# Two attention blocks over four images a core: six tiles of each middle image turned by DMA, one of them halved on ScalarE, and the front's pieces and banks rearranged

## The edit

In the six middle images three tiles of the second half (4, 5, 6) are moved by DMA, where before it was two. Tile 4 is halved by ScalarE, in two copies that stand behind its work in slots 5 and 6; GpSimd halves the others. The transposes of a middle image's moved halves all use the first half of `ps_trans`, and the "v0" and "v1" of the front use its second half. From the third image on the front's pieces are made one slot sooner. VectorE makes the front's low parts, and the reciprocals of the sums, behind the maximum of the slot. The writing and spreading of the inverse sums is issued a slot later, and for image 0 by SyncE. In the last image the order of quarters, their banks and buffers are changed, and its first quarter is turned at the end of the step before. The order of writes and fetches on SyncE in the middle images stays.

```diff
--- before.py
+++ after.py
...
-FIRST_MOVED, MOVED, LAST_MOVED = (0, 2), (3, 2), (2, 0)
-LAST_ORDER = (0, 1, 4, 2, 5, 3, 6, 7)
+FIRST_MOVED, MOVED, LAST_MOVED = (0, 2), (3, 3), (2, 0)
+LAST_ORDER = (0, 1, 4, 2, 3, 5, 6, 7)
+TAIL_TURNS = {0: (4,), 1: (2,), 2: (3, 5), 3: (6,), 4: (7,)}
 LAST_STORES = (slice(0, HALF), slice(HALF, HALF + QUARTER), slice(HALF + QUARTER, N))
 PLANES = 4
 HALVE_PIECES = 4
+BY_SCALAR = (4,)
+HALVED_IN = {5: (4, 0), 6: (4, 1)}
 EXT = C + 2
...
 for _f in range(2, STEPS):
-    AT_END[_f - 1, 6] = (_f, "q0")
-    AT_END[_f - 1, 7] = (_f, "v0")
-    AT_END[_f, 0] = (_f, "q1")
-    AT_END[_f, 1] = (_f, "v1")
-    AT_END[_f, 2] = (_f, "v2")
+    for _i, _name in enumerate(("q0", "v0", "q1", "v1", "v2")):
+        _at = TILES * (_f - 1) + (6 if _f == 2 else 5) + _i
+        AT_END[_at // TILES, _at % TILES] = (_f, _name)
 def turn_in(a, slot):
...
     if a == 1:
         return (0, slot + 2) if slot < 6 else None
+    if a == STEPS:
+        return (a - 1, slot + 1) if slot < 7 else None
     return a - 1, slot
...
         front_emptied = sem("front_emptied")
         halves_ready = sem("halves_ready")
+        scalar_halves_ready = sem("scalar_halves_ready")
         halves_written = [sem(f"halves_written{i}") for i in range(PLANES)]
         moved_ready = [[sem(f"moved_ready{i}_{half}") for half in (0, 1)] for i in (0, 1)]
...
-        FRONT, OUT, TRANS = 0, 1, 2
+        FRONT, OUT, TRANS, TRANS_SECOND = 0, 1, 2, 3
         OPENING_BANK = {(0, "var"): OUT, (0, "q0"): OUT, (0, "v0"): TRANS, (0, "v1"): OUT, (1, "v0"): OUT, (1, "mean"):
                         OUT}
         def bank_number(f, name):
+            if f >= 2:
+                return TRANS_SECOND if name in ("v0", "v1") else FRONT
             return OPENING_BANK.get((f, name), FRONT)
         def bank(f, name):
-            return (ps_front, ps_out, ps_trans)[bank_number(f, name)][:, 0:HALF]
+            return (ps_front[:, :], ps_out[:, :], ps_trans[:, 0:HALF], ps_trans[:, HALF:N])[bank_number(f, name)]
         def emptied_before(f, name):
...
             if moved_in(b, quarter // 4):
-                at = quarter % 2 * HALF
+                at = 0 if 0 < b < STEPS - 1 else (quarter + b) % 2 * HALF
                 return ps_trans[:, at:at + 2 * P * (4 - moved_in(b, quarter // 4))]
             banks = [*ps_scores, ps_trans][(quarter - 4) % 3] if b == STEPS - 1 else ps_trans
             return banks[:, i * HALF:(i + 1) * HALF]
...
         def turned(b, quarter):
-            return (*probs_t, g[0])[quarter % 3] if b == STEPS - 1 else probs_t[quarter % 2]
+            return (g[0], *probs_t)[quarter % 3] if b == STEPS - 1 else probs_t[quarter % 2]
         def product_before_turned(b, quarter):
-            if b < STEPS - 1 or quarter < 2:
-                return turn(b, quarter) - 1
-            return turn(b, quarter) - 2
+            return turn(b, quarter) - (2 if b == STEPS - 1 else 1)
+        def out_bank(b, half):
+            return ps_front if (b, half) == (STEPS - 1, 0) else ps_out
+        def halved_by_scalar(b, tile):
+            return 0 < b < STEPS - 1 and tile in BY_SCALAR
+        def halved_before(b, tile, by_scalar):
+            return len([1 for c in range(b + 1) for t in moved_tiles(c) if (c, t) < (b, tile)
+                        and halved_by_scalar(c, t) == by_scalar])
         def moved_quarter(b, quarter):
...
             def write_halves(b, tile):
                 n = moved_tile(b, tile)
-                sp.wait_ge(halves_ready, HALVE_PIECES * (n + 1))
+                if halved_by_scalar(b, tile):
+                    sp.wait_ge(scalar_halves_ready, 2 * (halved_before(b, tile, True) + 1))
+                else:
+                    sp.wait_ge(halves_ready, HALVE_PIECES * (halved_before(b, tile, False) + 1))
                 sp.dma_start(planes[n], halves[n % PLANES][:, :, :]).then_inc(halves_written[n % PLANES], 16)
             def fetch_transposed(b, tile):
...
             write_halves(0, 4)
             write_halves(0, 5)
             fetch_transposed(0, 4)
+            write_inverses(sp, 0)
             fetch_transposed(0, 5)
+            spread_inverses(sp, 0)
             for b in range(1, STEPS):
                 tiles = moved_tiles(b)
                 for i, tile in enumerate(tiles):
...
                         gain_and_shift(a + 1, after.block)
                 def halve_if(tile):
-                    if now and tile in moved_tiles(a):
+                    if now and tile in moved_tiles(a) and not halved_by_scalar(a, tile):
                         halve(a, tile)
                 if a == 1:
...
                                bias=neg_max[parity][:, tile:tile + 1],
                                accum_out=row_sum[parity][:, tile:tile + 1]).then_inc(exp_done, 1)
+            def halve_plane(b, tile, h):
+                if tile in moved_tiles(b) and halved_by_scalar(b, tile):
+                    n = moved_tile(b, tile)
+                    if h == 0:
+                        act.wait_ge(exp_done, TILES * b + tile + 1)
+                        wait(act, halves_written[n % PLANES], 16 * (n // PLANES))
+                    act.activation(halves[n % PLANES][:, h, :], probs[b % 2][:, tile, :].bitcast(U16)
+                                   .rearrange("p (k h) -> p h k", h=2)[:, h, :], ACT.Copy) \
+                        .then_inc(scalar_halves_ready, 1)
             def opening(zero, one, two):
                 setup(0)
...
                 high("v2", 1)
                 exponentials(8, 1, 1, 0)
                 high_probs_half(0, 1, 1)
-                write_inverses(act, 0)
                 exponentials(9, 1, 1, 1)
                 high_probs_half(0, 2, 0)
                 high_probs_half(0, 2, 1)
                 exponentials(10, 1, 1, 2)
-                spread_inverses(act, 0)
                 high_probs_half(0, 3, 0)
                 high_probs_half(0, 3, 1)
                 high("q1", 1)
...
                     if turn_in(a, slot):
                         high_probs(*turn_in(a, slot))
+                    if (a, slot) == (STEPS - 1, TILES - 1):
+                        high_probs(STEPS - 1, 0)
                     if (a, slot) == (1, 7):
                         high("v0", 2)
                     if now:
                         exponentials(8 * a + slot, a, parity, slot)
-                    if now and a > 1 and slot == 0:
+                    if now and a > 1 and slot == 1:
                         write_inverses(act, a - 1)
-                    if now and a > 1 and slot == 2:
+                    if now and a > 1 and slot == 3:
                         spread_inverses(act, a - 1)
                     if after and slot - 3 - late(a) in (0, 1):
                         normalised_half(a + 1, after.source, slot - 3 - late(a))
+                    if now and slot in HALVED_IN:
+                        halve_plane(a, *HALVED_IN[slot])
             pipeline(opening, step)
...
                 else:
                     pe.wait_ge(hn_low_ready, 2 * f + (0 if name in ("q0", "v0") else 1))
                 wait(pe, front_emptied, emptied_before(f, name))
+                if (f, name) == (2, "v0"):
+                    pe.wait_ge(trans_emptied, emptied_before_quarter(1, 0))
                 hn_ = hn_split[f % 2]
                 if name in PIECES:
                     for tile in PIECES[name]:
...
                     pe.wait_ge(exp_done, 6 if (b, half) == (0, 0) else TILES * b + 4 * half + 4)
                 if b < STEPS - 1 or quarter > 5:
                     wait(pe, trans_emptied, emptied_before_quarter(b, 4) + i + 1 if (b, quarter) == (STEPS - 1, 7) else
-                         bank_emptied(b, quarter, i))
+                         bank_emptied(b, quarter, 1 - i if b == STEPS - 1 else i))
                 key = (2 * of_keys + i) * P
                 for j in range(4):
                     mm = pe.transpose(trans_bank(b, quarter, i)[:, j * P:(j + 1) * P],
...
                     return
                 if of_keys == 0:
                     pe.wait_ge(exp_done, TILES * b + 4 * half + 4)
-                pe.wait_ge(trans_emptied, bank_emptied(b, quarter, quarter % 2))
+                if (b, quarter) == (STEPS - 1, 0):
+                    pe.wait_ge(front_emptied, use(b, "v1") + 1)
+                pe.wait_ge(trans_emptied, bank_emptied(b, quarter, (quarter + (1 if 0 < b < STEPS - 1 else 0)) % 2))
                 bank_ = by_keys(trans_bank(b, quarter))
                 for k in range(2):
                     key = (2 * of_keys + k) * P
...
                 pe.wait_ge(trans_emptied, emptied_through(b, quarter))
                 for c, ps in enumerate(last_banks):
+                    if quarter == 4:
+                        pe.wait_ge(out_scaled, 2 * b + c)
                     for i in range(2):
                         key = 2 * (quarter % 4) + i
                         columns = slice(i * HALF + c * QUARTER, i * HALF + (c + 1) * QUARTER)
...
```

(34 more changed lines are left out.)

## The computation

```python
# x: (32, 128, 32, 32); block 0 with 32 groups, block 1 with 8; eps 1e-5
def block(x, gamma, beta, Wq, bq, Wk, bk, Wv, bv, Wo, bo):
    xn = group_norm(x) * gamma + beta            # (b, c, h, w)
    t = xn.reshape(b, c, h * w).transpose(0, 2, 1)
    q, k, v = t @ Wq.T + bq, t @ Wk.T + bk, t @ Wv.T + bv
    attn = softmax(einsum('bnc,bmc->bnm', q, k) * c ** -0.5)
    o = einsum('bnm,bmc->bnc', attn, v) @ Wo.T + bo
    return x + o.transpose(0, 2, 1).reshape(b, c, h, w)

def reference(x, ...):
    return block(block(x, ...L0), ...L1)
```

## The kernel as it stood

| what | value |
|---|---|
| time, median of 2 runs | 271.76 us (271.49 to 272.03) |
| the profiled execution's own time | 268.89 us |
| its span (core 4, the slowest) | 267.2 us |
| TensorE busy (PE) | 254.4 us, 95% |
| VectorE busy (DVE) | 227.3 us, 85% |
| ScalarE busy (ACT) | 176.1 us, 66% |
| GpSimd busy (POOL) | 171.8 us, 64% |
| DMA queue 1 (planes, images, results) | 41.04 MB, 66.5% of the 16 engines' span |
| tiles moved by DMA | 34, 512 KB each; a fetch lands 6.4 us after its issue (median) |

### Its profile

How to read it: one execution, slowest core, us unless ns; L and a number is a source line. 1 busy time by engine, 2 the same in 40 slices (tenths; PEclk the granted TensorE clock), 3 DMA queues, 4 the chain that set the end, 5 groups by cost and what they waited for, 6 DMA issues and landing times.

```text
span 267.2 us, 3992 instructions; the slowest of 8 cores (256.8 to 267.2 us)
## 1 busy us (share of the span) xinstructions
PE 254.4 (95%) x1281; PEld 211.5 (79%) x1281; DVE 227.3 (85%) x431; ACT 176.1 (66%) x316; POOL 171.8 (64%) x254
## 2 busy tenths in 40 slices
PE   7999999998899999999999999998799999998994
PEld 7978988876677888787787888786687888886884
DVE  2699996798899997999999999996789789877594
ACT  1358765755878866865778777973678577766350
POOL 4529371796899959993599949994699619010100
PEclk9999889999999988999999999999798899889999
DMA  5800699297569984999159996998978993940511
GB/s 152 242 2 1 189 201 248 62 235 196 93 212 211 287 166 134 274 259 195 37 209 206 259 174 136 273 163 198 156 267 211 238 224 128 268 106 9 166 44 39
DMA packets 80149, 45.88 MB, mean 172 GB/s; under 512 B 71808, under 2 KB 73600, under 8 KB 80128
## 3 DMA queue, kind: packets, MB, share of 16 engines
q1 hardware_dynamic: 78196, 41.04, 66.5%
q10 hardware_dynamic: 1932, 4.59, 5.6%
HBM read 6.82 MB, written 20.97 MB: 104 GB/s over the span
## 4 chain that ended last, share of the span: by engine, by line
PE 62%; DVE 20%; issue 7%; ACT 5%; DMA 2%; POOL 2%; ACTq 0%; SPq 0%; POOLq 0%; DVEq 0%
PE ps_out L961 8%; PE ps_out L963 7%; PE ps_out L962 7%; PE ps_scores L1045 7%; PE ps_scores L1046 7%; PE ps_scores L1048 7%; DVE ps_scores L1352 7%; DVE probs_t_low L1391 5%; PE ps_trans L1079 4%; PE ps_front L1006 3%; PE ps_scores L934 3%; ACT probs L860 3%; DMA probs<-planes 2%; PE ps_trans L1061 2%; POOL halves L656 1%
## 5 line engine op out<-in xcount | busy, mean ns | idle before, releaser
L656 POOL COPY halves<-probs 128x512 uint16<-128x512 uint16 x136 | 90.3, 711 | 6.1 <-ACT probs L860 6.0
L860 ACT ACTIVATE probs<-ps_scores,neg_max 128x1024 f32<-128x1024 f32 x62 | 69.3, 1117 | 36.8 <-DVE neg_max L1352 36.5
L1352 DVE CUSTOM_DVE_ANT_0 ps_scores<-ps_scores,row_term 128x1024 f32<-128x1024 f32 x62 | 76.0, 1226 | 8.9 <-PE ps_scores L1048 7.9
L961 PE MATMUL ps_out<-probs_t_high,v_high 128*128 128x512 f32 (+1 forms) x124 | 55.3, 446 | 6.1 <-DVE scaled L1411 4.4
L1391 DVE TENSOR_TENSOR probs_t_low<-probs,probs_t_high 128x512 fp32r<-128x512 f32 (+1 forms) x55 | 55.7, 1012 | 0.0
L1045 PE MATMUL ps_scores<-hn_s_high,g_high 128*128 128x512 f32 x122 | 51.4, 421 | 0.0
L963 PE MATMUL ps_out<-probs_t_high,v_low 128*128 128x512 f32 (+1 forms) x124 | 49.6, 400 | 0.0
L962 PE MATMUL ps_out<-probs_t_low,v_high 128*128 128x512 f32 (+1 forms) x124 | 49.4, 399 | 0.0
L1046 PE MATMUL ps_scores<-hn_s_low,g_high 128*128 128x512 f32 x122 | 49.3, 404 | 0.0
L835 ACT ACTIVATE probs_t_high<-probs 128x512 fp32r<-128x512 f32 (+1 forms) x55 | 39.6, 719 | 6.5 <-DMA probs<-planes 4.9
L677 POOL TENSOR_TENSOR image<-scaled,image 128x512 f32<-128x512 f32 x14 | 19.2, 1376 | 36.7 <-DVE scaled L1411 36.6
(11 more groups left out here) (178 smaller groups left out, 356.3 us busy)
## 6 DMA issues: line engine op xcount, KB each, us to landing
planes<-halves SPq DMA_DIRECT2D x34, 512.0 KB, 4.2
scale<-inverses ACTq DMA_DIRECT2D x7, 512.0 KB, 4.9
image<-in_x SPq DMA_DIRECT2D x3, 512.0 KB, 7.9
out<-image SPq DMA_DIRECT2D x3, 512.0 KB, 6.4
inverses<-inv_rows ACTq DMA_DIRECT2D x7, 128.0 KB
probs<-planes SPq DMA_TRANSPOSE x34, 6.4
image<-in_x SPq DMA_DIRECT2D x2, 256.0 KB, 2.8
w_raw<-in_weights SPq DMA_DIRECT2D x4, 128.0 KB, 5.0
```

The lines of the kernel that those rows point to most:

```text
L656: pool.tensor_copy(halves[n % PLANES][:, :, keys], words[:, :, keys]).then_inc(halves_ready, 1)
L860: act.activation(probs[parity][:, tile, :], scores_banks(a, tile)[:, :], ACT.Exp, scale=-1.0, bias=neg_max[parity][:, tile:tile + 1], accu ...
L961: pe.matmul(ps, stationary[HIGH], moving[HIGH], start=start, stop=False)
L1352: dve.tensor_tensor_reduce(out=banks[:, :], in0=banks[:, :], in1=row_term[parity][:, tile:tile + 1].broadcast_to([P, N]), scale=-1.0, scal ...
```

## Measured

Slower: a run takes 7.0% more time than it did.

The kernel after takes 292.14 us (median of 11 runs) where the kernel before took 271.19 us on the same chips: a ratio of 1.0703, with a 95% interval of 1.061 to 1.0797 on the comparable runs. Against a forecast of 273.0 us with a range up to 282 us this is slower by some 19 us.

What follows compares the result with a forecast made beforehand. The prediction took TensorE (28.87 of 29.30 us busy in a middle step) and VectorE (28.20) as both close to the bound. It summed 271.8 - 3 - 1 + 5.4 to about 273.0 us, range 264 to 282.

Steps and rivals of the forecast that it cites:

- The late fetch: Middle-step boundaries: tile 2's fetch, behind the write of tile 4, lands at 128.0 but is wanted at 124.60, 3.4 us late.
- The 0.6 us for the write: SyncE's queue: time taken by the write of tile 4 before the 6.62 us fetch of tile 2.
- 0.9 us lost at each boundary "net of slack": Six middle-step boundaries: the late tile 2 costs 0.9 us each after slack, 5.4 us in all.
- the whole gain of 5.3 us: TensorE, six middle steps: two of four transposes fewer per key quarter save 0.88 us a step, 5.3 us.
- The 3 us given for it: Middle steps: the part of TensorE's 5.3 us expected in the time, with VectorE given half of TensorE's gain.
- the 1 us for the tail: Tail of 23.20 us, 4.69 us of it without TensorE work: its new order may give 1 us.

## Looking back

### Why the prediction was wrong

**The main cause** of the measured slowdown of 7% (9.8% on another chip) is an order on SyncE's queue: the fetch of tile 2, which the next step wants first, stands behind the write of tile 4, which now waits until ScalarE's second copy behind exponential 6. With five tiles, so at the old traffic, the kernel stood at 1.0864 of the kernel before; the same kernel with only this fetch put ahead of this write stood at 1.0265, on another chip. Six points, about 15.7 us of 262, where one and the same kernel, the changed one, differed by 2.8 points between chips. In the changed kernel itself, with its six tiles, the same edit left 1.0539, so there the order alone carries 1.6 to 4.4 points, and the rest comes back only when the sixth tile goes too (see below).

**The late fetch was foreseen and its lateness well sized.** The prediction let the write go 2.2 us after exponential 6 began and the tile land 7.2 us after the write, 3.4 us late. In the trace the write went at 130.71 us, 2.2 us after the exponential's 128.53, the tile landed at 138.0, and over six boundaries ScalarE waited 3.3 us in the mean (20.0 us together on the slowest core). The 0.6 us for the write stands in none of the prediction's rows; in the trace before a single write held SyncE's queue for 0.33 to 0.87 us.

**The step that failed is the price of it: 0.9 us lost at each boundary "net of slack", 5.4 us.** The two five-tile kernels just named give 15.7 / 6 = 2.6 us. The slack wasn't worth what was deducted for it. VectorE had 28.20 of 29.30 us to do before, 1.1 us of slack, so by estimate some 2.2 us of a delay of 3.3 us are lost; and TensorE's gap is followed by work at the lower level of its clock: at one boundary it idled 1.44 and 1.60 us and then gave products 0.43 us apart instead of 0.23, at a mean granted clock of 0.58 over 4 us, part of them at 1.2 GHz. How the 2.6 us divide between the two is not measured. The Trainium skill, page "TensorE: Matmul & The Clock Gate", section "The HAM clock gate (the "warmup" mystery)", has the half rate as the default and activity as what lifts it; this trace agrees, with TensorE at work without a gap from 142 us and the clock back at 1.00 from 146 us on.

**A cost was left out: the sixth tile's traffic.** The prediction counted the tile as a saving on TensorE and gave DMA no price. Added alone to the kernel before, the same write and fetch in each middle image (no write in the first), with no engine's work waiting for them, made it 4.4% slower (3.5 to 5.3%), some 11.6 us, more than the whole gain of 5.3 us that the transposes could bring. The fetches that are waited for went out later from SyncE's queue: its waits for GpSimd's halves fell from 67.2 us or more to 52.3 or less, for it was still busy with the added transfers. In the changed kernel it partly hides behind the late write: the five-tile kernel with the late write has 8.6 of 9.8 points. Once the order is mended it stands out again: 1.0539 with six tiles against 1.0265 with five, in separate comparisons whose intervals overlap, and on one chip 273.7 to 276.8 us against 266.4 to 270.1 for five tiles all halved by GpSimd.

**A second cost was left out: the late scale.** The diff moved the reciprocals behind the maximum and the spread of the inverse sums one slot on; the prediction passed over both. VectorE then stood 2.73 us in slot 5, until 158.50 us, for a scale issued at 151.31. With five tiles halved by GpSimd the kernel was 2.4% above the kernel before, and with the sums early again its one comparable run was at 259.36 us and the next at 263.38, against 261.56 to 264.44: back level, on few runs.

**The gains did not show.** 48 transposes went (176 to 128 instructions of one form), yet TensorE's busy time over the cores is 248.3 to 255.0 us, where it was 246.4 to 254.4. On core 1 it went from 248.7 to 254.8 us while the mean granted clock fell from 0.976 to 0.944: fewer instructions, more of them at the lower clock. The 3 us given for it and the 1 us for the tail were not measured by themselves. The three costs also don't add up to the whole: 6.0, 4.4 and about 2.4 points make 12.8, where 7.0 and 9.8 were measured, so the costs overlap; that one wait hides another is the likely reason.

### What to carry to other kernels

In a queue that issues in order, look at what each transfer stands behind, not only at when its own data are ready: a write released late by another engine delays every fetch behind it, and moving one line was worth six points here. Where DMA is busy for most of a step, a transfer that nothing waits for still costs, because it makes late the ones that are waited for: count its time in the issuing engine's queue too. Price a delay in a step by the slack of the busiest engines (here 28.20 of 29.30 us leave 1.1 on VectorE and 28.87 leave 0.4 on TensorE), then add the time at the lower clock that follows the gap.

### What the runs showed of the hardware

Two things weren't expected. One 512 KB write and one transposed fetch more in each middle image (no write in the first), added alone to the kernel before, raised the share of queue 1 on core 0 from 68.6% of the span to 78.2%, and ScalarE's waits for fetched tiles there from 6.0 us to 17.0; over the cores from 4.2 to 10.2 us to 10.3 to 17.6. A fetch took hardly longer from issue to landing (median 5.9 to 6.5 us by core, then 6.2 to 6.7).

The scale goes out on ScalarE's queue and the fetches on SyncE's, and still they take from each other. With only the added traffic on SyncE's queue the scale's landing rose from a median of 4.9 to 5.8 us by core to 5.7 to 7.0. With the scale of the changed kernel issued a slot earlier the fetches landed a median 6.3 to 7.3 us after their issue, where it was 6.1 to 6.5, and the waits for them rose from at most 20.5 us a core to as much as 35.8, in one execution each. The Trainium skill, page "DMA: Bandwidth & Descriptors", section "Issuing engines are not separate DMA queues", says that transfers of all issuers run on the same 16 DMA engines and interleave; these landing times agree with it.
